# A graph network's first attention sums: a longer direct period, paired minima on VectorE and constant products one tile ahead

**Profile.** One profiled execution on the slowest core, in us unless ns is written; L12 is line 12 of the kernel. 1 busy time (PEld: TensorE's weight loads), 2 busy tenths in 40 slices (PEclk: granted clock), 3 DMA queues, 4 the chain that ended last, 5 costly groups with the idle time before them and its releaser, 6 DMA issues. The chain is left out here.

```text
span 1843.1 us, 54389 instructions
## 1 busy us (share of the span) xinstructions
PE 1576.7 (86%) x22195; PEld 1457.8 (79%) x22195; DVE 1387.9 (75%) x2300; ACT 1268.5 (69%) x2036; POOL 801.2 (43%) x530
## 2 busy tenths in 40 slices
PE   5689999995599994888898888866997999999995
PEld 2689999995488773777787777756997899999995
DVE  7889999971578874999999999976886444444545
ACT  1456699974455545998998889855775666666665
POOL 1898554411045545889889888923000000000000
PEclk8899999996799996999999999978999999999998
DMA  1100000000212236011101100011000000000001
GB/s 67 48 9 11 9 11 9 9 4 10 63 42 67 71 86 116 8 47 42 47 8 43 47 28 26 7 39 41 30 15 2 22 21 1 4 4 1 18 1 57
DMA packets 65095, 54.85 MB, mean 30 GB/s; under 512 B 16089, under 2 KB 58810, under 8 KB 64754
## 3 DMA queue, kind: packets, MB, share of 16 engines
q1 hardware_dynamic: 61527, 48.87, 9.8%
q0 software_dynamic: 3328, 2.56, 0.7%
HBM read 39.58 MB, written 11.83 MB: 28 GB/s over the span
## 5 line engine op out<-in xcount | busy, mean ns | idle before, releaser
L2842 PE MATMUL sage_acc<-sage_cr,sage_hl 128*128 128x448 f32 x1750 | 375.9, 370 | 11.2 <-DVE sage_hl L2958 11.2
L2842 PEld LDWEIGHTS sage_acc<-sage_cr,sage_hl 128*128 128x128 f32 x1750 | 323.9, 189 | 35.2 <-DVE sage_hl L2958 11.3
L2656 PE MATMUL branch_acc<-z_room,branch_mask 128*128 128x102 bf16 (+1 forms) x5000 | 292.4, 212 | 58.8 <-DVE branch_mask L2585 42.9
L2868 ACT ACTIVATE sage_cr<-k_C 128x896 fp32r<-128x896 bf16 x250 | 235.2, 944 | 137.9 <-PE sage_acc L2842 132.7
L2591 DVE TENSOR_TENSOR branch_mask<-branch_mask,k_C 128x3126 bf16<-128x3126 bf16 x160 | 304.0, 1934 | 31.3 <-ACT branch_mask L2559 30.3
L2656 PEld LDWEIGHTS branch_acc<-z_room,branch_mask 128*128 128x128 bf16 (+1 forms) x5000 | 253.2, 99 | 81.5 <-DVE branch_mask L2585 46.4
L490 POOL DMA_INDIRECT z_room<-records,e_rows x100 | 217.7, 2177 | 152.9 <-PE swp_pT L608 87.1
L2928 DVE CAST sage_cr<-k_C 128x896 fp32r<-128x896 bf16 x250 | 127.9, 512 | 197.4 <-PE sage_acc L2842 197.4
L2559 ACT ACTIVATE branch_mask<-z_room 128x3126 bf16<-128x3126 f32 x80 | 225.0, 2889 | 29.3 <-PE branch_acc L2656 21.9
L2559 ACT ACTIVATE branch_mask<-branch_row,z_room 128x3126 bf16<-128x3126 f32 x80 | 225.3, 2890 | 26.0 <-PE branch_acc L2656 24.0
L2798 POOL TENSOR_TENSOR sage_xr<-sage_xr,sage_b 128x640 f32<-128x640 f32 x5 | 7.8, 1579 | 460.8 <-DMA sage_xr<-x 460.8
(11 more groups left out here) (340 smaller groups left out, 3076.5 us busy)
## 6 DMA issues: line engine op xcount, KB each, us to landing
l_v<-in_edge_attr SPq DMA_DIRECT2D x75, 96.0 KB, 1.9
z_room<-dst_row SPq DMA_DIRECT2D x12, 384.0 KB, 6.6
branch_row<-dst_row SPq DMA_DIRECT2D x12, 384.0 KB, 5.9
x<-l_x SPq DMA_DIRECT2D x10, 320.0 KB, 4.3
link<-table SPq DMA_DIRECT2D x8, 212.5 KB
z_room<-dst_row SPq DMA_DIRECT2D x4, 411.0 KB, 7.1
branch_row<-dst_row SPq DMA_DIRECT2D x4, 411.0 KB
z_room<-records,e_rows POOLq DMA_INDIRECT x100
```

The source lines that it names most:

```text
L2656: ins = pe.matmul(block_of(e, t)[0:wide.stop - wide.start], mask[:, slot(e, s), wide], v[:, s, 0:2, :, :].rearrange("p x r c -> p (x r c)" ...
L2842: ins = pe.matmul(acc[:, bank, 0:hi - lo], hl[:, part, g % RING, :], cr[:, n % CR_SLOTS, lo - first:hi - first], start=g == 0 and part == ...
L2868: nc.scalar.activation(cr[:, n % CR_SLOTS, 0:hi - lo], k.C[:, s, lo:hi], ACT.Copy).then_inc(raised_a, 1)
```

**Old kernel.**

| | before |
|---|---|
| measured time, median of 3 | 1847.91 us |
| profiled execution, its own time | 1844.94 us |
| its span | 1843.1 us |
| granted TensorE clock, mean | 0.942 |
| first mask instruction on ScalarE starts | 717.1 us |
| last one starts | 1212.3 us |
| mask activations, ScalarE | 160 |
| mask minima, VectorE | 160 |
| direct masks, VectorE | 40 |

**Reference program.**

```python
def gat_conv(x, src, dst, W, att_src, att_dst, bias, heads, out_c, concat):
    xh = (x @ W).reshape(N, heads, out_c)
    a_src = jnp.sum(xh * att_src, axis=-1)
    a_dst = jnp.sum(xh * att_dst, axis=-1)
    alpha = jax.nn.leaky_relu(a_src[src] + a_dst[dst], 0.2)
    m = jax.ops.segment_max(alpha, dst, num_segments=N)
    e = jnp.exp(alpha - m[dst])
    s = jax.ops.segment_sum(e, dst, num_segments=N)
    coef = e / s[dst]
    out = jax.ops.segment_sum(xh[src] * coef[:, :, None], dst, num_segments=N)
```

**Change tried.** The direct period goes from five tiles to six, so a head has 21 raised tiles and 4 direct ones. Where both of two adjacent tiles (from tile 2 on) are raised and the first lies in an even slot, VectorE takes both minima in one instruction, which waits for both raises. The room for the head's sums moves from a mask slot to the head's own row, so the mask ring has no hole, and the row for the head after the next is loaded once the sums are stored. TensorE makes the constant products of tile s + 1 before the mask products of tile s, and starts a head's first products before the two shared banks are reduced. GpSimd prepares v in three parts (7, 9 and 9 tiles) with six instructions a part in place of seven. The loops over heads are written out on all engines but GpSimd.

```diff
-PERIOD = 5
+PERIOD = 6
-V_PARTS = tuple((lo, lo + PERIOD) for lo in range(0, TILES, PERIOD))
+V_PARTS = ((0, 7), (7, 16), (16, TILES))
...
-        UNITS = TILES + 1
         FIRST = 2
-        AFTER_ROOM = FIRST + MASKS - 1
...
-        def slot(e, s):
-            return (e * UNITS + (s if s < FIRST else s + 1)) % MASKS
+        def slot(h, s):
+            return (h * TILES + s) % MASKS
         def freed(h, s):
-            before = s - MASKS + 1 if FIRST <= s < AFTER_ROOM else s - MASKS
-            return h * TILES + (before + 1 + TILES)
+            return h * TILES + (s - MASKS + 1 + TILES)
+        def pair(h, s):
+            return (s >= FIRST and s + 1 < TILES and not direct(s) and not direct(s + 1)
+                    and slot(h, s) % 2 == 0)
+        def masks_upto(h, s):
+            return sum(not pair(i // TILES, i % TILES) for i in range(h * TILES + s + 1)) + pair(h, s)
...
# ScalarE
+                            act.wait_ge(tiles_done, freed(h, s))
...
+                            nc.scalar.activation(mask[:, slot(h, s), 0:LIVE], row[e][:, 0:LIVE], ACT.Relu,
+                                                 bias=g.att[:, 1, h + s * heads:h + s * heads + 1],
+                                                 scale=RISE).then_inc(raised, 1)
...
# VectorE
+                    def masked_pair(h, s):
+                        at = mask[:, slot(h, s):slot(h, s) + 2, 0:LIVE]
+                        dve.wait_ge(raised, h * RAISED + (raised_upto[s] + 2))
+                        dve.tensor_tensor(at, at, k.C[:, s:s + 2, 0:LIVE], ALU.min).then_inc(masked, 1)
...
                         for s in range(FIRST, TILES):
-                            masked_tile(e, u, h, s)
+                            if pair(h, s):
+                                masked_pair(h, s)
+                            elif not pair(h, s - 1):
+                                masked_tile(e, h, s)
...
# TensorE: all_of makes constant products, near_of mask products
+                    own_banks(0)
+                    for h in range(heads):
+                        near_of(h, 0, 0, OWN)
+                        all_of(h, 1, 0, OWN)
+                        pe.wait_ge(reduced, h * REDUCES + (REDUCES + 1))
+                        all_of(h, 0, OWN, TILES)
...
+                        near_of(h, 0, OWN, TILES).then_inc(tiles_done, 1)
+                        all_of(h, 1, OWN, TILES)
+                        for s in range(1, TILES):
+                            if s < LAST:
+                                all_of(h, s + 1, 0, TILES)
+                            elif h + 1 < heads:
+                                own_banks(h + 1)
+                            near_of(h, s, 0, TILES).then_inc(tiles_done, 1)
```

More of the change, by code:

```diff
@@ L2406, in branch_sums @@
         v_cols = TILES * 9 * w1
-        assert ATT + -(-v_cols // 2) <= SUMS_AT
+        assert ATT + -(-v_cols // 2) + TILES // PERIOD * heads <= SUMS_AT
         v = (k.roomf[:, ATT:ATT + -(-v_cols // 2)].bitcast(BF16)[:, 0:v_cols]
              .rearrange("p (t x r c) -> p t x r c", x=3, r=3, c=w1))
-        rest = m.sb("rest", [P, V_PARTS[0][1], 2, w1], F32)
+        rest = m.sb("rest", [P, max(hi - lo for lo, hi in V_PARTS), 2, w1], F32)
         tab = k.link[:, 0:TILES * w1].rearrange("p (t c) -> p t c", c=w1)
-        low = m.sb("low", [P, TILES // PERIOD, heads], F32)
+        low_at = ATT + -(-v_cols // 2)
+        low = (k.roomf[:, low_at:low_at + TILES // PERIOD * heads].rearrange("p (s h) -> p s h", h=heads))
         assert nc.sbuf_base <= k.link_at
@@ L2424, in direct @@
             return s % PERIOD == DIRECT
-        def pieces(s):
-            return ((0, TILES),)
         def cols(lo, hi):
             return slice(lo * P, min(hi * P, LIVE))
-        raised_upto = [sum(len(pieces(u)) for u in range(s) if not direct(u)) for s in range(TILES + 1)]
-        masked_upto = [sum(len(pieces(u)) for u in range(s)) for s in range(TILES + 1)]
-        RAISED, MASKED = raised_upto[TILES], masked_upto[TILES]
-        UNITS = TILES + 1
+        raised_upto = [sum(not direct(u) for u in range(s)) for s in range(TILES + 1)]
+        RAISED, MASKED = raised_upto[TILES], TILES
         FIRST = 2
-        AFTER_ROOM = FIRST + MASKS - 1
         REDUCES = 2
-        assert 2 * UNITS % MASKS == 0 and not direct(AFTER_ROOM)
-        def slot(e, s):
-            return (e * UNITS + (s if s < FIRST else s + 1)) % MASKS
+        def slot(h, s):
+            return (h * TILES + s) % MASKS
         def freed(h, s):
-            before = s - MASKS + 1 if FIRST <= s < AFTER_ROOM else s - MASKS
-            return h * TILES + (before + 1 + TILES)
+            return h * TILES + (s - MASKS + 1 + TILES)
[4 more added lines that the diff above has]
+            return sum(not pair(i // TILES, i % TILES) for i in range(h * TILES + s + 1)) + pair(h, s)
         def room(e, n):
-            flat_room = mask[:, ((e + 1) * UNITS + FIRST) % MASKS, :].bitcast(F32)
             if n == 0:
-                return flat_room[:, 0:TILES * 2 * w1].rearrange("p (t x c) -> p t x c", x=2, c=w1)
-            return flat_room[:, TILES * 2 * w1:TILES * 3 * w1].rearrange("p (t c) -> p t c", c=w1)
+                return row[e][:, 0:TILES * 2 * w1].rearrange("p (t x c) -> p t x c", x=2, c=w1)
+            return row[e][:, TILES * 2 * w1:TILES * 3 * w1].rearrange("p (t c) -> p t c", c=w1)
         def block_of(e, t):
@@ L2462, in block_of @@
             return acc[:, banks[e][t // PER_BANK], at:at + 2 * half]
[L2464 to L2467, removed]
         with nc.Block() as block:
@@ L2475, in load_rows @@
                             at = cols(*chunk)
-                            sp.dma_start(row[e][:, at], g.dst_row[bass.ds(h, 1), at].rearrange("a n -> (a n)")
+                            sp.dma_start(row[e][:, at], g.dst_row[h:h + 1, at].rearrange("a n -> (a n)")
                                          .partition_broadcast(P)).then_inc(row_in[e][x], 16)
                     def load_tab(h):
-                        sp.dma_start(tab[:, :, :], g.table[bass.ds(h, 1)].rearrange("a p t c -> p (a t) c")
+                        sp.dma_start(tab[:, :, :], g.table[h:h + 1].rearrange("a p t c -> p (a t) c")
                                      ).then_inc(tab_in, 16)
[L2483 to L2493, removed]
                     load_tab(0)
@@ L2496, in _ @@
                     load_rows(1, 1)
[L2497 to L2503, removed]
+                    for h in range(1, heads):
+                        sp.wait_ge(v_ready, h * len(V_PARTS))
+                        load_tab(h)
+                        e = (h - 1) % 2
+                        sp.wait_ge(added, h)
+                        sp.dma_start(g.sums[h - 1:h].rearrange("a p t c -> p (a t) c"), room(e, 1)
+                                     ).then_inc(stored, 16)
+                        if h + 1 < heads:
+                            sp.wait_ge(stored, 16 * h)
+                            load_rows(e, h + 1)
                     sp.wait_ge(v_ready, heads * len(V_PARTS))
@@ L2506, in _ @@
                     sp.wait_ge(tiles_done, heads * TILES)
-                    sp.wait_ge(stored, 16 * heads)
+                    sp.wait_ge(stored, 16 * (heads - 1))
                     sp.dma_start(k.sums1[:, 0:heads - 1].rearrange("p h t c -> p h (t c)"),
@@ L2516, in _ @@
                     with pool.Fori(0, heads) as h:
-                        link = Chain(pool, v_chain, h * (len(V_PARTS) * 6))
+                        link = Chain(pool, v_chain, h * (len(V_PARTS) * 5))
                         pool.wait_ge(tab_in, h * 16 + 16)
@@ L2525, in _ @@
                                                     share[:, lo:hi, :, bass.ds(h, 1)].broadcast_to(shape), ALU.mult))
[L2526 to L2529, removed]
                             pool.nop(nofuse=True)
-                            link(pool.tensor_copy(of[:, :, :, 2, :], r))
+                            link(pool.tensor_copy(of[:, :, :, 0, :], r))
+                            link(pool.tensor_tensor(r, r, of[:, :, :, 0, :], ALU.subtract))
+                            pool.nop(nofuse=True)
+                            link(pool.tensor_copy(of[:, :, :, 1, :], r))
+                            link(pool.tensor_tensor(of[:, :, :, 2, :], r, of[:, :, :, 1, :], ALU.subtract))
                             pool.nop(nofuse=True)
@@ L2544, in _, with head @@
                     act.wait_ge(parts_ready, 1)
-                    def head(e, u, h):
+                    def head(e, h):
                         for s in range(TILES):
@@ L2549, in head @@
                                 continue
[L2550 to L2562, removed]
+                            act.wait_ge(tiles_done, freed(h, s))
+                            if s == 0:
+                                for arrived in row_in[e]:
+                                    act.wait_ge(arrived, h // 2 * 16 + 16)
```

(87 more changed lines are left out.)

**After the run.** The edit cost 4.2% of the run time.

The changed kernel took 1923.53 us (median of 4 runs, 1916.92 to 1927.14) beside 1846.7 us for the kernel before (median of 4): ratio 1.0416, 95% interval 1.0381 to 1.0451. It is 77 us slower. The forecast was 1902 us, 1880 to 1918: the side was right, the time lies above the range.

The account below looks back on a forecast made before the run. The four-slot mask loop, stalling ScalarE's raises behind pairs, was to bound the head: 69 us for 25 tiles plus 1 to 2 at the border, about 70 against 62.7, +55 us over nearly eight heads: 1902 us, 1880 to 1918.

Parts of the forecast that it names:

- the side: Whole kernel: slower, by over 0.3% with chance 0.86; faster by over 0.3% 0.09, within 0.3% 0.05.
- ScalarE as the pace: First attention: ScalarE's mask raises, one every 2.81 us, set the head's time; a 21st raise adds 2.8 us.
- The length of the inner loop: Loop through the four mask slots: six tiles take 10.9 + 5.6 = 16.6 us against 14.1 of raises.
- the rule behind it: Slot loop: a pair with a direct tile among the next two leaves ScalarE 8.5 us of work, stalling some 2.4.
- the step: Slot loop: a pair's two raises, double minimum and products take 10.9 us, so six tiles take 16.6 us.
- the sum: Inner loop: 10.9 + 5.6 = 16.6 us; whole kernel: 7.0 to 7.5 us over nearly eight heads, +55 us.
- The wait and the long instruction: A pair in the slot loop: two raises (5.7 us), then a double minimum (about 3.7 us), before products (1.4 us).
- The head's border: Between heads: the direct mask and the reductions stand behind each other on VectorE, costing 1 to 2 us more.
- strongest way to the other side: First attention: slack hides the stalls and 21 raises set the head at about 61 us: saves 14 us, 1834 us.

**Why the side was right and the time wrong.**

**The main cause.** The double minimum makes the slowdown. With every minimum single and the rest of the change in place the kernel took 1847.34 us (1.0022 times the kernel before, 0.9992 to 1.0053) where the change took 1923.53 us; with the pairs alone put into the kernel before it took 1948.06 us (1.0555). A mask slot is raised by ScalarE, cut by VectorE, read by TensorE and only then raised again, and there are four slots. A pair's first tile waits for a second raise (2.8 us) and then for an instruction of 3.4 us in place of one of 1.8 us, so its slot comes free some 4.4 us later. The slot of the second tile comes free some 3.6 us later, an estimate: 1.6 us for the longer instruction and 2.0 us from the start of the first tile's products to the start of its own, at the full clock. ScalarE then stands: it waited 106.1 us for products in the stage, and 33.0 us with single minima. What the pair saves is small: 2 x 1786 - 3416 = 156 ns each, 60 times, 9.4 us on an engine that has idle time.

The Trainium skill's page "VectorE: DVE Perf Modes" (section "Side-by-side: where the cycles go for N=2048 bf16") gives a bf16 instruction of 2048 elements the same 150 or so cycles of init and decode in every mode that it lists, at 0.96 GHz. If that start is paid once for each instruction, an estimate from that page is 156 ns saved for each pair, and this case's trace agrees: 156 ns by the medians.

**ScalarE as the pace: right inside the head, not at its border.** The prediction read that the raises set the head's time. With single minima ScalarE raised 14 tiles in 39.19 us without a gap, and the six tiles from direct tile 14 to 20 took 14.1 us, five raises of 2.81 us. But 21 raises are 59 us, and the head took 63.4: behind the border ScalarE waited 3.22, 0.56 and 1.16 us for products.

**The length of the inner loop: right in size, wrong in where it stalls.** The prediction said 16.6 us for six tiles. The changed kernel took 16.2 to 17.3 us from direct tile 8 to 14, 16.2 to 18.7 us from tile 14 to 20, and 13.9 to 15.5 us from tile 2 to 8. But the rule behind it, that only a pair with a direct tile among the next two stalls ScalarE, failed: with pairs kept only where the next two tiles are raised ones, the kernel took 1909.23 us (1.0344), 82% of the pair's cost with 60% of the pairs, some 22 us of its loss from tile 14 to 20 and some 32 us at the border. Inside the head the step left out the pair's second tile. Its products come after the first's, and with a direct tile as the third behind it, the next raise needs its slot: 4.16 us of waiting in the changed kernel. So the size was partly luck: the sum had only the first tile's stall, the full clock, and 3.7 us for a double minimum that took 3.42 us by the median.

**The wait and the long instruction are two costs.** Two single minima behind the pair's wait for both raises took 1860.86 us (1.0098). So the joint wait costs about 14 us, and the one long instruction, behind which the products of both tiles start late, about 59 us, with what the lower clock adds to it. The prediction summed both and was right to.

**The head's border: the term that was mis-sized.** The prediction gave the border 1 to 2 us more than the loop's pace, and so about 70 us a head. At 16.6 us for six tiles the border's seven tiles are 19.4 us, so it allowed about 21; the changed kernel took 24.4 to 26.5 us, on average 25.0, from the direct tile 20 to the direct tile 2 of the next head, and 73.35 us for a head. So the term was 5.6 us and not 1 to 2. Most of it isn't the pair's: with single minima the border took 20.4 to 21.5 us, on average 20.7, where seven tiles at 14.1 us for six are 16.5, so 4.2 us above the pace; the kernel before shows 4.7 (15.9 us over the border, 11.2 for five tiles elsewhere). With pairs only between tiles 8 and 20 the border took 21.6 to 21.8 us and the kernel 1886.02 us (1.0236). The late pair before the border delays the last products, the reduction waits 2.73 us for them, and the direct mask behind it on VectorE comes later too. Some 4 us over seven borders are 28 us too little in the sum. The stretch from tile 2 to 8, on average 14.7 us and not 16.6, gives back 15 over eight heads, the stretch from tile 8 to 14, on average 16.45, gives back 1, and the stretch from tile 14 to 20, on average 17.1, takes 4. The sum also rounded down: 7.0 to 7.5 us a head are 56 to 60 us over eight heads, not 55. These terms make 17 to 21 of the 21.5 us between 1902 and 1923.53; the rest isn't placed.

**The clock.** The prediction left it out. In the changed kernel TensorE waited 2.8 us and more for a pair, and the granted clock was 0.87 over the stage (0.96 before): products behind such waits ran at 1.2 GHz, 2.44 us a tile for 1.42. With products of zeros in the waits the mean stayed at 0.96, with the loops at the upper level of 2.4 GHz, and the kernel took 1922.77 us all the same (1.0447). That alone proves little, since the zero products take 1.78 us each time and held back masks that were ready. But in a stretch from tile 14 to 20 where they held back none and the granted clock was 1.00, six tiles took 16.5 us, where single minima took 14.1 and the changed kernel 17.6 on average in the even heads. So the loss is there at the full clock, and in this stretch the clock may add about 1 us to 2.4. The border behind even heads, 22.8 us in place of 25.3, may hold another 2.5 us of it. That makes some 14 us over four such stretches and four such borders, an estimate; what share of the whole loss the clock has stays open.

**Where the gain went that the rest of the change promised.** The prediction's strongest way to the other side was 61 us a head with single minima. It came to 63.4 us. The wait for GpSimd is gone (TensorE's idle time before the constant products, 24.3 us in the stage with 16.2 of them for GpSimd, became 1.0 us in the changed kernel), and GpSimd is busy 548.2 us of the whole execution for 801.2. But the 21st raise adds 2.8 us a head, and the border's direct mask behind the reductions now keeps TensorE 4.90 us and ScalarE 3.22 us waiting. One wait was exchanged for another.

**What to carry to other kernels.**

Here merging two instructions saved one start, and it gave back both results at the later time. In a ring of buffers follow every merged item, the second too, from the moment its slot is filled to the moment it is free, and compare that with the work that the producer has until it needs the slot; here 156 ns were bought with some 4.4 us of latency. Count a border between iterations by its own chain of instructions, not as the loop's mean pace plus a bit. Here the trace of the kernel before already showed 4.7 us above the pace.

**What the runs showed of the hardware that was not expected.**

A GpSimd instruction stretched with the VectorE instruction beside it. In the changed kernel a cast of 306 elements took 3.45 us beside a double minimum and another, with VectorE idle, 0.45 us:

```profile
1055.88 3.58 DVE L2574 TENSOR_TENSOR branch_mask<-branch_mask,k_C 128x6252 bf16<-128x6252 bf16 x1 [3.80 <-ACT branch_mask L2538]
1056.32 3.45 POOL L2511 CAST z_room<-branch_rest 128x306 bf16<-128x306 f32 x1
...
1060.75 0.45 POOL L2514 CAST z_room<-branch_rest 128x306 bf16<-128x306 f32 x1
```

The Trainium skill's page "SBUF — State Buffer" (section "SBUF: two separate sides") says that the two engines share a pair of ports, held by one of them for a whole instruction. The trace agrees: the cast ended at 1059.77 us, 0.31 us behind the minimum, which ended at 1059.46 us. It cost nothing here, as GpSimd stood idle most of the stage.
